# Two-layer graph network on Trainium2: the fourth slot's mask moves into the bias of ScalarE's products

**Trace summary.** The page is one execution under the profiler, slowest core; times in us unless marked ns, Lnnn a source line. Parts: engine busy times, 40 slices in busy tenths (PEclk is TensorE's granted clock), DMA queues, the critical chain, the costliest instruction groups (busy, mean ns, idle before and its releaser), DMA issues. The chain is left out here.

```text
span 4892.4 us, 72949 instructions
## 1 busy us (share of the span) xinstructions
PE 4143.6 (85%) x18335; PEld 2087.8 (43%) x18335; DVE 4642.3 (95%) x8209; ACT 3094.0 (63%) x8097; POOL 3573.7 (73%) x2967
## 2 busy tenths in 40 slices
PE   2199999999999999788888888888888888888870
PEld 2155555555555555433333333333333333333330
DVE  6499999999999999699999999999999999999987
ACT  1133333333333333188888888888888888888874
POOL 6587766776777776188888888888888888888855
PEclk6599999999999999699999999999999999999995
DMA  7422222222222221022222222222222222222224
GB/s 237 111 57 57 56 56 56 56 56 56 56 56 55 55 56 55 23 80 84 86 88 86 86 83 88 86 88 81 88 88 86 83 86 88 86 86 83 88 82 118
DMA packets 291720, 385.21 MB, mean 79 GB/s; under 512 B 126597, under 2 KB 214958, under 8 KB 290925
## 3 DMA queue, kind: packets, MB, share of 16 engines
q1 hardware_dynamic: 192617, 273.24, 16.5%
q0 software_dynamic: 98528, 91.37, 9.1%
q10 hardware_dynamic: 416, 19.20, 1.2%
HBM read 160.84 MB, written 241.80 MB: 82 GB/s over the span
## 5 line engine op out<-in xcount | busy, mean ns | idle before, releaser
L1094 POOL DMA_INDIRECT xg<-x1tab,edge x1712 | 2150.7, 1256 | 524.2 <-issue 514.7
L839 PE MATMUL pagg<-ohh,stt 128*128 128x512 bf16 x5136 | 1725.3, 379 | 34.0 <-DVE ohh L751 28.6
L1179 PE MATMUL ps<-work,ident 128*128 128x512 f32 x3424 | 1593.4, 598 | 90.8 <-DVE work L1294 89.9
L840 PE MATMUL pagg<-ohh,stt 128*128 128x270 bf16 x5136 | 1430.3, 278 | 0.0
L1179 PEld LDWEIGHTS ps<-work,ident 128*128 128x128 f32 x3424 | 632.0, 189 | 731.0 <-issue 632.3
L1242 DVE TENSOR_TENSOR work<-pw,xg 128x1024 f32<-128x1024 f32 x856 | 908.6, 1082 | 15.9 <-DMA xg<-x1tab,edge 15.4
L839 PEld LDWEIGHTS pagg<-ohh,stt 128*128 128x128 bf16 x5136 | 502.5, 98 | 705.5 <-DVE ohh L751 85.4
L628 POOL DMA_INDIRECT bg<-btab,mt x428 | 559.2, 1307 | 331.2 <-DMA mt<-meta 259.0
L795 ACT CAST joined<-rest 128x256 bf16<-128x256 f32 x214 | 87.0, 407 | 1115.3 <-DVE rest L717 1115.3
L1112 ACT ACTIVATE work<-work,mt 128x256 f32<-128x256 f32 x1712 | 734.9, 510 | 0.0
L751 DVE TENSOR_SCALAR ohh<-iota_hi,hi 128x782 bf16<-128x782 f16 x1712 | 716.9, 439 | 0.0
(11 more groups left out here) (275 smaller groups left out, 4532.9 us busy)
## 6 DMA issues: line engine op xcount, KB each, us to landing
ssum<-state SPq DMA_DIRECT2D x214, 512.0 KB
smax<-state SPq DMA_DIRECT2D x214, 256.0 KB
etab<-joined SPq DMA_DIRECT2D x214, 204.0 KB, 1.9
edge<-etab SPq DMA_DIRECT2D x214, 204.0 KB, 2.3
xg<-x1tab,edge POOLq DMA_INDIRECT x1712
tab<-in_edge_attr_dram ACTq DMA_DIRECT2D x1, 12500.0 KB, 62.4
mt<-meta SPq DMA_DIRECT2D x428, 7.5 KB, 2.1
bg<-btab,mt POOLq DMA_INDIRECT x428, 2.6
```

The lines of the kernel that those rows point to most:

```text
L839: pe.matmul(pagg[:, 0, :], w, ohh[:, h, i, 0:CUT], start=False, stop=False, skip_group_check=True)
L840: ins = pe.matmul(pagg[:, 1, 0:HI - CUT], w, ohh[:, h, i, CUT:HI], start=False, stop=False, skip_group_check=True)
L1094: g.indirect_dma_start(xg[:, b % 4, i, :], None, x1tab, bass.IndirectOffsetOnAxis(ap=edge[:, b, i, EW - 1:EW], axis=0)).then_inc(x_in[b % ...
L1179: return pe.matmul(ps[:, i // G4, :], ident[:, :], work[:, b % 4, i, :, :, :].rearrange("p i a o -> p (i a o)"), start=False, stop=i % G4 ...
```

**Timings so far.**

| what | us |
|---|---|
| time, median of 3 runs | 4898.15 (4897.12 to 4898.41) |
| the profiled execution's own time | 4894.11 |
| its span in the trace | 4892.4 |
| VectorE (DVE) busy | 4642.3 (95%) |
| TensorE (PE) busy | 4143.6 (85%) |
| GpSimd (POOL) busy | 3573.7 (73%) |
| ScalarE (ACT) busy | 3094.0 (63%) |
| the masks, L1112, 1712 instructions | 734.9 |
| ScalarE's small products, L1122, 3424 instructions | 631.8 |

**Computes.**

```python
def _L1_gnn_ref(feat, efeat, W_msg, b_msg, W_attn, b_attn, src, dst):
    w_m = (efeat @ W_msg + b_msg).reshape(E, in_f, -1)
    w_a = (efeat @ W_attn + b_attn).reshape(E, in_f, -1)
    h_src = feat[src][:, :, None]
    e1 = w_m * h_src
    e2 = w_a * h_src
    seg_max = jax.ops.segment_max(e2, dst, num_segments=N)
    ex = jnp.exp(e2 - seg_max[dst])
    denom = jax.ops.segment_sum(ex, dst, num_segments=N)
    attn = ex / denom[dst]
    ft = jax.ops.segment_sum(e1 * attn, dst, num_segments=N)
    return ft.sum(axis=1)
x = _layernorm(x + _L1_gnn_ref(x, edge_attr_16, ...), axis=-1)    # 200000 edges, 6250 nodes, 16 channels
...
```

**Patch.** In the loop of the second layer ScalarE's products of slot 3 take that slot's mask word as their bias, and the mask instruction of slot 3 is left out. The bias is added to the logits and to the messages of the slot, where before the mask was added to the logits alone. The first maxima wait for `fourth_used` as well as for `masked`, whose count is seven a tile where it was eight. `J` is 8 and `G4` is 4.

```diff
 def mask_slots(at, lo, hi):
     n, b, r = at
     for i in range(lo, hi):
+        if i == 3:
+            continue
         if i % 2 == 0:
             act.wait_ge(w_used, 2 + H * n + i // 2 + 1)
-        if i == 3:
-            act.wait_ge(fourth_used, n + 1)
         s = work[:, b % 4, i, :, 0, :]
         act.activation(s, s, ACT.Identity, bias=word(b, MASKS + i)).then_inc(masked, 1)
...
 for c in range(D):
     ins = act.activation(work[:, b % 4, 3, c, :, :].rearrange("p a o -> p (a o)"), pw[:, 3, 2 * D * c:2 * D * (c + 1)],
-                         ACT.Identity, scale=xg[:, b % 4, 3, c:c + 1])
+                         ACT.Identity, bias=word(b, MASKS + 3), scale=xg[:, b % 4, 3, c:c + 1])
 ins.then_inc(fourth_used, 1)
...
 def first_maxima(at):
...
-    v.wait_ge(masked, J * n + G4)
+    v.wait_ge(fourth_used, n + 1)
+    v.wait_ge(masked, (J - 1) * n + G4 - 1)
     v.tensor_tensor(out(0, 2), s[:, 0:2], s[:, 2:4], ALU.max)
-    v.wait_ge(masked, J * n + J)
+    v.wait_ge(masked, (J - 1) * (n + 1))
     v.tensor_tensor(out(2, 4), s[:, 4:6], s[:, 6:8], ALU.max).then_inc(chain, 1)
```

**Effect.** The kernel now needs 0.67% more time.

| | before | after |
|---|---|---|
| time, median us | 4897.2 (10 runs, 4895.66 to 4898.41) | 4930.97 (9 runs, 4914.47 to 4936.02) |
| ratio to before | 1 | 1.0067, 95% interval 1.0057 to 1.0077 |
| span of the profiled execution, us | 4892.4 | 4928.0 |
| GpSimd (POOL) busy, us | 3573.7 | 3374.7 |
| ScalarE (ACT) busy, us | 3094.0 | 3282.1 |

What follows compares the result with a forecast made beforehand. VectorE was taken to bound the second layer's 214-tile loop at 12.5 us a tile; ScalarE's 89 us of saved work lay off the path, so 4898.15 - 0 = about 4898 us, range 4891 to 4903 us.

Steps and rivals of the forecast that it cites:

- I take the bias to cost them nothing more: ScalarE's sixteen small products a tile, second layer: they already read a scale from memory, so the bias adds 0 us.
- ScalarE is off the path: Second layer's tile loop: VectorE, not the mask, sets the first maximum's start; last mask ends 3511.09, maximum starts 3511.44.
- The gathers come no sooner: Gathered rows that ScalarE's small products wait for: their arrival was to stay unchanged, so the saved mask gains nothing.
- the added wait on VectorE is hidden: One more wait ahead of L1253 costs nothing; two-wait L1242 starts 0.08 us before L1262 ends.
- the saved mask buys nothing: ScalarE gains 0.41 us a tile but spends it waiting for gathered rows: about 0.8 us where it was 0.36.
- The rival named for the slower side: Waits paid on VectorE: one more costs 0.09 us a tile, 19 us, giving 4917 us; slower by over 0.2%: chance 0.07.
- VectorE's idle 0.18 us before it carries the sums on: Idle before L1302, 0.18 us a tile: said to fall before the masks and wait for TensorE's sums, which masks don't feed.
- one large instruction, the first of the second maxima: VectorE's loop: apart from L1302, every large instruction was said to start before the one ahead of it has ended.

**Why the prediction was wrong.**

It said 4898 us, no change, by four steps.

**"I take the bias to cost them nothing more": this step failed.** It was taken, not read from a row. ScalarE's sixteen small products of a tile, which already had a scale from memory, went from 2.96 to 4.40 us with the bias, 0.09 us each, against 0.40 us saved by one mask less. With the bias left out and everything else of the change kept, the kernel took 4897.58 us where the kernel before, run beside it, took 4895.53, no difference clear of noise (ratio 0.9994 to 1.0013); with the bias alone put on the kernel before, from a column of zeros, 4932.7 us. The bias is the main cause, and the whole of the loss (4930.97 us against 4897.2) hangs on it. The Trainium skill, in *ScalarE: Activation LUTs*, section *What ACT_TABLE_LOAD costs*, states that each `[128,1]` pointer operand adds about 93 ns to an ACTIVATE; both traces agree (1.44 us / 16 = 0.09 us).

**That ScalarE is off the path: true for one ordinary tile, and no further.** The slack was read from a tile inside the loop. Once in 8 tiles ScalarE's loop goes round and ScalarE stands still, 1.6 to 1.9 us before the change and 2.0 to 2.3 after; before it caught up unseen, and with 1.04 us a tile more to do it doesn't. The saved mask buys nothing at this place: in both kernels ScalarE goes on 3.5 to 3.8 us after VectorE has started its instruction that carries the sums on (`ps`, `corr`), so the 1.44 us of the products is lost in full. VectorE was then held 24 times, 22.1 us in all of the profiled execution. With the same work on ScalarE and its loop written out for 16 tiles, the holds were 11, they cost 11.8 us, and the kernel took 4907.76 us.

Six of the 24 holds were large, 2.1 to 2.25 us where the others were 0.43 to 0.75. In these TensorE was given 1.2 GHz in place of 2.4 for 3.4 us (granted clock 0.64 and 0.79 of full speed in two stretches of 3 us), and four of its products took 3.03 us in place of 1.88. It had waited 1.40 us for VectorE and then 0.17 to 0.32 us for ScalarE just before, but at one of the small holds it waited 1.40 and 0.31 us and kept 2.4 GHz, so what brings the fall is open. The number of large holds differs between kernels: six here, nine where the bias was put on the kernel before, three with the longer loop. That the wide spread of the times after (4914 to 4936 us, where before spanned 3 us) comes from it is likely and was not tested.

**"The gathers come no sooner": wrong, a second chain.** They came sooner, and the prediction didn't ask what they do to VectorE. GpSimd's lead over VectorE, counted in gathers at the same point of each tile, was 24 throughout the loop before the change and grew to 40 after it. GpSimd and VectorE disturb each other in this loop: gathers were stretched from 0.94 up to 2.36 us behind VectorE's instructions with two inputs in SBUF, and such a gather ended 0.8 us after them. The holds let GpSimd run further ahead, until it waited for buffers and its gathers started together with two maxima and a product of VectorE, which then took 0.02 to 0.05 us longer: 12.64 us a tile where it was 12.52, 12.1 us in all of the profiled execution. The kernel before, made only to start with four tiles gathered, had this turn in 200 tiles, 24.6 us, with no bias and no hold in them. The Trainium skill, in *SBUF — State Buffer*, section *SBUF: two separate sides*, describes the port pair that the two share as an exclusive lock, taken by whichever instruction starts first; the stretched gathers agree in kind, and that the lengthened maxima are the same lock is the reading that fits, not one that a run took apart.

**That the added wait on VectorE is hidden, and that the saved mask buys nothing: both held.** The kernel with the wait added, the mask out and no bias had every turn of its loop at 12.51 to 12.53 us; ScalarE waited 0.90 us for gathered rows where it had waited 0.36. The rival named for the slower side, a price of 0.09 us for each added wait and 4917 us, had the right sign by a mechanism that this run rules out. Two readings behind these steps were loose, without effect on the sum: VectorE's idle 0.18 us before it carries the sums on (3509.52 to 3509.70) falls while the six masks run (from 3508.60), not ahead of them; and one large instruction, the first of the second maxima (3512.76), starts 0.04 us after the one ahead of it has ended, not before.

Open: what ScalarE waits for at its loop's turn, as the records show no releaser. A wait for its instructions fits: in all 131 stops of the six traces one packet of 8 KB on the DMA queue of kind "instruction" starts 1.75 to 2.02 us before ScalarE goes on, and with the loop written out for 16 tiles that queue moved 106 packets in place of 144. No run takes it apart. Open too is why the kernel started with four tiles gathered ran its first tiles at 12.52 us before it went over to 12.64.

**What to carry to other kernels.**

Moving work into an operand of instructions that are already there is free only if the operand is: sixteen small instructions with one more number per partition each cost 1.44 us to save one instruction of 0.40. Read an engine's slack where its loop goes round, not only in the middle of it, for a stop of about 2 us once in 8 tiles used up what an ordinary tile seemed to leave. Work saved ahead of such a stop may buy nothing: here it only made the stop longer. Where two engines that disturb each other run in a steady phase, holds can move them to another one for the rest of the loop.

**What the runs showed of the hardware.**

- ScalarE ACTIVATEs of 128x32 from PSUM to SBUF with a scale per partition started 0.17 us apart (16 in 2.96 us), with a bias column as well 0.26 us apart (16 in 4.40), the same for words that a DMA writes for every tile and for a fixed column of zeros.
- ScalarE stood still each time its loop went round: 1.6 to 1.9 us in the kernel before and 2.0 to 2.3 us in the kernel after, ending 3.5 to 3.8 us after VectorE's L1302 (L1303) started in both. Written out for 16 tiles a turn in place of 8, it stood still 11 times in the trace in place of 24.
- The granted clock of TensorE fell to half for 3.4 us at a time, six times in the loop of the kernel after and never in that of the kernel before. Each fall came after waits of 1.40 us and 0.17 to 0.32 us, but waits of 1.40 and 0.31 us also passed without one. The holds of VectorE with such a fall cost 2.1 to 2.25 us, those without one 0.43 to 0.75.
- GpSimd's indirect gathers and VectorE's turn can lock into a period together: eight gathers of 0.94 us and 0.30 us between them are 9.9 us, and were stretched to 12.52 us, VectorE's own turn, for the whole loop of the kernel before.
